# One last chain block and its hand-over to the experts in another order, with TensorE repeats, and a first expert part of 21 tiles

## The edit

- The first part's windows go from 6 to 7, which makes 21 tiles of it and 50 of the second part.
- In window 15, TensorE repeats a product of `ident` with 512 columns of `w_proj` (`keep_busy`): eight times ahead of window 14's attention output, four times behind the late chunks 4 and 5, eight times behind window 14's turn, and twice ahead of the last sums of y. The results are overwritten. Window 14's router product moves from window 15 to behind the last y products; the late chunks 6 and 7 are summed together, behind `y_near`.
- On TensorE, ScalarE and VectorE the first seven or eight expert steps stand in another order against attention, turn, router and counts; one or two more of them stand ahead of the last count.
- GpSimd issues 15 sort DMAs in window 15, where it issued 13.
- VectorE makes the fill addresses right behind the last `ends`, and the rest of the second table is spread over four steps.
- SyncE issues three weight loads and five row loads ahead of y's store, and the fills behind the weights of tile 16, ahead of those of tiles 17 to 20; four, not five, weight loads of the second part stand ahead of its rows.

```diff
...
 MT = NT + E
 REGION = NT * P + P
 NF = NT + E - 1
-WA = 6
+WA = 7
 TA = -(-(WA * TW * P - E * (P - 1)) // P)
 LN_EPS, RMS_EPS = 1e-5, 1e-6
 
...
         gate_up_we = sb("gate_up_we", [P, E, 2, I])
         down_we = sb("down_we", [P, IC, E, D])
         NR, NX, NV, NG, NH, NO = 32, 4, 24, 6, 3, 12
-        PE_TAIL, ACT_TAIL, DVE_TAIL = 6, 4, 6
+        PE_TAIL, ACT_TAIL, DVE_TAIL = 7, 6, 8
         w_tile = [sb(f"w_tile{n}", [P, I + IC * P]) for n in range(NG)]
         xs_t = [sb(f"xs_t{n}", [P, P]) for n in range(NX)]
         silu = two("silu", [P, IC * P])
...
 
         def finish_sync(eng):
 
-            fill_regions(eng)
-            for tile in range(TA, TA + NG - 1):
+            for tile in range(TA, TA + 4):
                 load_weights(eng, tile)
             eng.wait_ge(s_sorted, 16 * (NT - WA * TW))
             eng.wait_ge(s_pad, 16 * (1 + E))
             for tile in range(TA, TA + NG):
                 load_rows(eng, tile)
+            load_weights(eng, TA + NG - 2)
             for tile in range(TA, NF):
                 if tile + NG < NF:
                     load_rows(eng, tile + NG)
...
                 after(eng, s_xturn, tile)
                 after(eng, s_up, tile - NX)
                 A(xs_t[tile % NX][:, :], turn_ps(tile)[:, 0:P], ACT.Copy).then_inc(s_xt, 1)
-            tile = step - 1
-            if 0 <= tile < NF:
-                after(eng, s_sum, tile)
-                after(eng, s_var, tile - 2)
-                A(res2_sq[tile % 2][:, :], res2[tile % NV][:, :], ACT.Square, scale=D ** -0.5,
-                  accum_out=var2[:, tile:tile + 1]).then_inc(s_var, 1)
+            def squares():
+                tile = step - 1
+                if 0 <= tile < NF:
+                    after(eng, s_sum, tile)
+                    after(eng, s_var, tile - 2)
+                    A(res2_sq[tile % 2][:, :], res2[tile % NV][:, :], ACT.Square, scale=D ** -0.5,
+                      accum_out=var2[:, tile:tile + 1]).then_inc(s_var, 1)
+
+            if step >= TA:
+                squares()
             tile = step + 2
             if 0 <= tile < NF:
                 after(eng, s_gate, tile)
                 after(eng, s_hid, tile - 2)
                 A(silu[tile % 2][:, :], g_ps(tile)[:, 0:IC * P], ACT.Silu).then_inc(s_silu, 1)
+            if step < TA:
+                squares()
 
         roots = [0] + list(range(TA - 4, NF - 3, 3)) + [NF - 2, NF - 1, NF]
         root_of = {tile: n for n in range(len(roots) - 1) for tile in range(roots[n], roots[n + 1])}
...
             for n in range(TA, NV):
                 v.memset(res2[n][:, D:D + 1], (LN_EPS * D) ** 0.5)
             for n, step in enumerate(range(DVE_TAIL, NF + 1)):
-                if n < 3:
-                    table_b(eng, 6 * n, 6 * n + 6)
                 expert_dve(eng, step)
+                if n < 4:
+                    table_b(eng, (7, 9, 13, 15)[n], (9, 13, 15, n_table_b)[n])
 
         def pads(eng):
 
...
             for n in range(TA):
                 v.memset(res2[n][:, D:D + 1], (LN_EPS * D) ** 0.5)
 
-        def centre_down(eng):
+        w_down = down_we[:, :, :, :].rearrange("p c e d -> p (c e) d")
+
+        def down_means(eng):
 
             v = nc.vector
-            w_down = down_we[:, :, :, :].rearrange("p c e d -> p (c e) d")
             eng.wait_ge(s_wdown, 16)
             v.tensor_reduce(down_mean, w_down, AX, ALU.add).then_inc(s_wmean, 1)
             eng.wait_ge(s_wmean, 1)
             v.tensor_scalar(down_mean, down_mean, 1.0 / D, None, ALU.mult).then_inc(s_wmean, 1)
+
+        def centre_down(eng):
+
+            v = nc.vector
             eng.wait_ge(s_wmean, 2)
             v.tensor_tensor(w_down, w_down, down_mean.unsqueeze(2).to_broadcast([P, IC * E, D]), ALU.subtract) \
                 .then_inc(s_wmean, 1)
...
                 b.wait(act, "y_sq", win)
                 b.step("ms", win, go)
 
+            def keep_busy(n, times):
+
+                def go():
+                    for _ in range(times):
+                        i = mm(y_ps[0], ident[:, :], w_proj[:, 0:4, :], start=True, stop=True, skip_group_check=True)
+                    return i
+                b.step(f"warm{n}", w, go)
+
             def late_chunks(label, first, last):
 
                 out = y_ps[w % 2 if b.last else p % 2].rearrange("p (n c) -> p c n", c=NCH)[:, first:last, :]
...
                 b.wait(act, "y_sq", w - 2)
                 b.wait(dve, "y_n7", w - 2)
                 y_chunks(w, 0)
+                b.wait(dve, "y_n7", p)
+
+                keep_busy(0, 8)
                 attention(p)
                 late_chunks("y1", 4, 6)
-                late_chunks("y1_6", 6, 7)
+                keep_busy(1, 4)
                 turn(p)
-                router(p)
+                keep_busy(2, 8)
                 return
 
             if b.tail:
-                late_chunks("y1_7", 7, 8)
                 b.wait(dve, "y_prod3", p)
-                y_deltas()
+                y_deltas("y_near")
+                late_chunks("y", 6, 8)
+                router(o)
+                keep_busy(3, 2)
                 y_sums(p, post_ps[:, 0:2 * T])
                 if not b.dry:
                     b.wait(act, "d_keep7", p)
...
                 residual(p)
                 if not b.dry:
                     expert_pe(b.eng, -1)
+                count(NW - 3)
+                if not b.dry:
                     expert_pe(b.eng, 0)
-                attention(p)
-                if not b.dry:
-                    expert_pe(b.eng, 1)
-                count(NW - 3)
-                if not b.dry:
-                    expert_pe(b.eng, 2)
-                turn(p)
-                if not b.dry:
-                    expert_pe(b.eng, 3)
                 b.wait(dve, "before", NW - 3)
                 b.wait(dve, "ends", NW - 3)
                 count(NW - 2)
+                if not b.dry:
+                    expert_pe(b.eng, 1)
+                attention(p)
+                if not b.dry:
+                    expert_pe(b.eng, 2)
+                    expert_pe(b.eng, 3)
+                    expert_pe(b.eng, 4)
+                turn(p)
+                if not b.dry:
+                    expert_pe(b.eng, 5)
                 router(p)
                 if not b.dry:
-                    expert_pe(b.eng, 4)
-                    expert_pe(b.eng, 5)
+                    expert_pe(b.eng, 6)
                 b.wait(dve, "before", NW - 2)
                 b.wait(dve, "ends", NW - 2)
                 count(NW - 1)
...
                 log_root(p)
                 x1(p)
                 keep(NCH * w + 6)
+                keep(NCH * w + 7)
                 x1_turned(p)
-                keep(NCH * w + 7)
-                router_logits(p)
                 return
 
             if b.tail:
                 y_square()
+                router_logits(o)
                 y_root()
                 if not b.dry:
                     nc.scalar.preload_act_table_set("silu_and_others")
-                    for step in range(-3, 1):
+                    for step in range(-3, 2):
                         expert_act(b.eng, step)
                 variance(p)
                 b.step("ln_ln", p, lambda: A(rstd[:, :], var[:, :], ACT.Copy, bias=LN_EPS, scale=1.0 / D))
                 if not b.dry:
-                    expert_act(b.eng, 1)
+                    expert_act(b.eng, 2)
+                    expert_act(b.eng, 3)
                 x1(p)
                 if not b.dry:
-                    expert_act(b.eng, 2)
+                    expert_act(b.eng, 4)
                 x1_turned(p)
                 if not b.dry:
-                    expert_act(b.eng, 3)
+                    expert_act(b.eng, 5)
                 router_logits(p)
                 return
 
...
                 q_times_s(w, 1)
                 sort_to(w0 + 2, w0 + 4)
                 q_times_s(w, 2)
-                sort_to(w0 + 4, w0 + 6)
+                sort_to(w0 + 4, w0 + 7)
                 q_times_s(w, 3)
-                sort_to(w0 + 6, w0 + 8)
+                sort_to(w0 + 7, w0 + 10)
                 q_times_s(w, 4)
-                sort_to(w0 + 8, w0 + 10)
+                sort_to(w0 + 10, w0 + 12)
                 context(p)
                 q_times_s(w, 5)
-                sort_to(w0 + 10, w0 + 12)
+                sort_to(w0 + 12, w0 + 15)
                 q_times_s(w, 6)
-                sort_to(w0 + 12, w0 + 13)
                 return
 
             if b.tail:
-                w0 = SORTED[w - 1] + 13
+                w0 = SORTED[w - 1] + 15
                 q_times_s(p, NCH - 1)
                 sort_to(w0, w0 + 10)
                 context(p)
-                sort_to(w0 + 10, w0 + 14)
+                sort_to(w0 + 10, w0 + 13)
                 b.wait(act, "ln_ln", p)
                 mul("ln_r", p, rstd[:, :], rstd[:, :], minus_half[:, :].to_broadcast([P, TW]), ALU.pow)
-                for win in range((w0 + 14) // TW, NW):
```

(64 more changed lines are left out.)

## The computation

```python
def reference(x, ...):                                   # x: 16 x 512 x 128
    x = layernorm(x + attn(x))
    return layernorm(x + ffn(x))

def attn(x):                                             # 16 heads of 8 channels
    q, k, v, gate = x @ Wq.T, x @ Wk.T, x @ Wv.T, x @ Wg.T
    beta = sigmoid(x @ Wb.T); alpha = exp(-exp(A_log) * softplus(x @ Wa.T + dt_bias))
    q, k = unit length for each head; q = q / sqrt(8)
    for t in range(512):                                 # the chain, one state S for each head
        S = S * alpha[t]
        S = S + outer(k[t], (v[t] - k[t] @ S) * beta[t])
        y[t] = q[t] @ S
    return (rmsnorm(y) * norm_w * silu(gate)) @ Wo.T + bo

def ffn(x):                                              # 8 experts of 352, the best one for each token
    e = argmax(x @ router_w.T)
    return (silu(x @ gate_w[e].T) * (x @ up_w[e].T)) @ down_w[e].T
```

## Where the time went without the edit

| what | value |
|---|---|
| median of three runs | 818.64 us |
| the profiled execution's own time | 817.57 us |
| its span | 815.8 us |
| granted TensorE clock, mean | 0.921 |
| PE busy | 684.4 us (84%) |
| DVE busy | 606.1 us (74%) |
| POOL busy | 653.5 us (80%) |
| ACT busy | 411.7 us (50%) |
| DMA rate, mean | 119 GB/s |

### One profiled run, no edit

How to read it: one execution, slowest core, us unless ns; L and a number is a source line. 1 busy time by engine, 2 the same in 40 slices (tenths; PEclk the granted TensorE clock), 3 DMA queues, 4 the chain that set the end, 5 groups by cost and what they waited for, 6 DMA issues and landing times.

```text
span 815.8 us, 13705 instructions
## 1 busy us (share of the span) xinstructions
PE 684.4 (84%) x3545; PEld 509.5 (62%) x3545; DVE 606.1 (74%) x1554; ACT 411.7 (50%) x1281; POOL 653.5 (80%) x800
## 2 busy tenths in 40 slices
PE   8679788898999989889999895886695878899990
PEld 3436365575765756657556574565574877899990
DVE  3899999999999999999999999897521522333330
ACT  6636555556556565565646652332121344555560
POOL 2989999999999999999999999885566255655564
PEclk9989999999999999999999997787595989999995
DMA  6723234233432334333442331173452355557630
GB/s 167 211 70 94 82 103 120 78 82 96 116 111 82 94 95 133 83 90 86 113 118 69 98 85 49 49 252 98 142 164 78 115 194 180 198 196 236 223 109 11
DMA packets 135917, 97.27 MB, mean 119 GB/s; under 512 B 95630, under 2 KB 110225, under 8 KB 135714
## 3 DMA queue, kind: packets, MB, share of 16 engines
q1 hardware_dynamic: 130514, 87.55, 36.1%
q0 software_dynamic: 4320, 8.43, 3.2%
q10 hardware_dynamic: 1008, 0.43, 0.2%
HBM read 39.80 MB, written 31.43 MB: 87 GB/s over the span
## 4 chain that ended last, share of the span: by engine, by line
DVE 43%; PE 22%; POOL 17%; issue 8%; another core or an unknown queue 4%; ACT 3%; DMA 1%; DVEq 0%; ACTq 0%; POOLq 0%
PE banks L432 10%; DVE banks L1817 8%; DVE upd L1805 7%; DVE banks L1791 6%; DVE prod L1775 5%; POOL q_prod L1255 4%; DVE banks L1801 4%; DVE mix L1795 4%; PE banks L445 4%; DVE upd L1786 3%; POOL u L1255 2%; PE banks L654 2%; POOL solve L1255 2%; PE banks L424 2%
## 5 line engine op out<-in xcount | busy, mean ns | idle before, releaser
L1255 POOL TENSOR_TENSOR q_prod<-s_keep,q_gam 128x512 f32<-128x512 f32 x128 | 139.8, 1097 | 11.5 <-ACT s_keep L965 10.9
L707 PE MATMUL banks<-q_prod,ident 128*128 128x256 f32 x496 | 117.4, 391 | 21.6 <-POOL q_prod L1255 21.5
L965 ACT ACTIVATE s_keep<-banks 128x128 f32<-128x128 f32 x128 | 49.9, 390 | 169.5 <-DVE upd L1805 165.7
L542 DVE TENSOR_TENSOR hid<-banks,silu 128x384 f32<-128x384 f32 x71 | 39.6, 558 | 124.5 <-issue 47.3
L432 PE MATMUL banks<-xs_t,w_tile 128*128 128x128 f32 x852 | 115.4, 287 | 18.2 <-ACT xs_t L462 8.7
L707 PEld LDWEIGHTS banks<-q_prod,ident 128*128 128x128 f32 x496 | 94.5, 195 | 46.1 <-POOL q_prod L1255 33.3
L432 PEld LDWEIGHTS banks<-xs_t,w_tile 128*128 128x128 f32 x852 | 106.6, 200 | 24.2 <-ACT xs_t L462 12.2
L1817 DVE TENSOR_REDUCE banks<-upd 128x128 f32<-128x640 f32 x127 | 105.1, 828 | 7.6 <-DVE upd L1805 0.5
L1791 DVE TENSOR_REDUCE banks<-prod 128x64 f32<-128x576 f32 x128 | 93.8, 733 | 0.0
L1775 DVE TENSOR_TENSOR prod<-banks,k_gam 128x512 f32<-128x512 f32 x128 | 88.4, 690 | 2.9
L1805 DVE TENSOR_TENSOR upd<-banks,k_end 128x512 f32<-128x512 f32 x127 | 87.7, 691 | 1.8
(11 more groups left out here) (214 smaller groups left out, 1473.5 us busy)
## 6 DMA issues: line engine op xcount, KB each, us to landing
w_tile<-gate_up_we SPq DMA_DIRECT2D x71, 352.0 KB
xs<-x_sorted SPq DMA_DIRECT2D x71, 64.5 KB, 2.4
x_ct<-in_x_ct SPq DMA_DIRECT2D x16, 256.0 KB, 2.9
k_dram<-kq_s SPq DMA_DIRECT2D x16, 256.0 KB, 2.9
q_dram<-kq_s SPq DMA_DIRECT2D x16, 256.0 KB, 3.6
out<-v_s SPq DMA_DIRECT2D x16, 256.0 KB, 2.7
out<-beta SPq DMA_DIRECT2D x16, 256.0 KB, 2.6
k_h<-k_dram SPq DMA_DIRECT2D x16, 256.0 KB
```

The costliest lines, as they stand in the source:

```text
L707: i = mm(out, ident[:, :], q_prod[m][:, :, d, :], start=(m == 0 and d == 0), stop=(d == DH - 1), skip_group_check=True)
L1255: b.step(label, win, lambda: tt(out, x, y, op))
```

## On the chip

Slower: a run takes 1.1% more time than it did.

| | before | after |
|---|---|---|
| median of ten runs | 817.99 us | 826.27 us |
| lowest to highest | 814.97 to 820.0 | 823.51 to 830.3 |
| ratio, 95% interval | | 1.0108 [1.0086, 1.0131] |
| the profiled execution's own time, its span | 817.57, 815.8 us | 827.22, 825.3 us |
| granted TensorE clock, mean | 0.921 | 0.927 |

The account below looks back on a forecast made before the run. No engine was taken as full; the last window's path to the experts over all engines bounds the time. Gains of 5.6 + 2 + 2 + 1.5 = 11 us took 818.6 to 807.5 us, range 794 to 818.

Parts of the forecast that it names:

- The repeats hold the clock, net 2 us gained.: Window 15 on TensorE: repeated matmuls keep the clock up, speeding last y products and late chunks; net gain 2 us.
- The number of tiles itself changes no work.: First expert part growing to 21 tiles: no change in work from the tile count itself, so no time counted.
- No bare wait at the hand-over, 5.6 us, and 2 us of clock.: TensorE between first and second expert parts: its 5.58 us wait goes, and 2 us more from the clock staying up.
- The stretch in which all engines crawl may shorten by 1.5 us.: The 13.12 us from 612.47 when all engines run slowly: the new order might shorten it, counted as 1.5 us.
- The other side.: Slower case, 828 us: repeats late at half clock (14 us), y 8 later, crawl 5 longer, half the hand-over gain; slower 0.11.

## Afterwards

### Why the prediction was wrong

The forecast was 807.5 us, 11 us faster; the kernel takes 826.3 us against 818.0. The main cause is two costs, both in what the change does, and both counted as nothing or as a gain: the TensorE repeats, and the outputs that a first part of 21 tiles puts off. With the repeats taken out the kernel took 820.4 us, 5.9 less. With the first part back at 17 tiles it took 821.2 us; with 21 tiles, but the norms and scatters of the outputs begun four steps earlier, at the step where they began before, 819.0 us. With repeats and 21 tiles both taken back it took 817.1 us, 0.9979 [0.9950, 1.0009] of the time before.

- **"The repeats hold the clock, net 2 us gained."** This step failed most. They hold the clock while they run: 1.00 granted from 560 to 580 us against 0.59, and the last y products took 2.32 us against 4.45. But TensorE works in order, and the repeats stand in line. Eight run 7.03 us ahead of window 14's attention, on which the copies of the last states and VectorE's last products wait. Eight more run 7.03 us right ahead of the last y products, whose input was there 7 us earlier. Without any of them these products took 4.64 us at half the clock and started 9.2 us sooner behind window 14's normed y, and the last normed y came 5.7 us sooner. The prediction set the length of the repeats against the clock and noted that they start early if the turn does, but it put no time to when the input of the products would be ready. It was ready just as the repeats began. The clock did not last either: behind the last repeats TensorE waited 1.54 us for ScalarE, the sums of the squared y then took 2.93 us against 2.00 before, and from 590 to 600 us 0.56 was granted against 0.79. The Trainium skill, "TensorE: Matmul & The Clock Gate", section "Why this matters for your kernels", advises against longer idle gaps in TensorE between runs of matmuls. The trace agrees as to the clock under the repeats and not as to the time: filling the gap would be a gain here only if nothing that the end depends on came to stand behind the filling.
- **"The number of tiles itself changes no work."** True of the work, false of its order. The outputs of the experts are first normed and scattered at the step that turns the first rows of the second part, so four tiles more mean that GpSimd and ScalarE start four steps later and catch up longer. While they do, three tiles take 7.9 us instead of 6.6. Behind the hand-over to the second part TensorE waited 13.2 us for ScalarE instead of 8.7, and 7.5 when the outputs began earlier.
- **"No bare wait at the hand-over, 5.6 us, and 2 us of clock."** The gain was there, and smaller: waits of 1.13 and 1.79 us in place of 5.58, and twelve matmuls behind it in 1.51 us in place of 2.77. With 17 tiles and the new order the wait was 3.65 us. The prediction put the late rows down to the eight fills. In the trace of before the fills ended at 651.10, and five weight loads, the last at 657.48, stood between them and the rows at 658.25. Five stand there in the changed kernel too, and the last of them waited for tile 18's up products until 669.3 us, with the last sort DMA issued at 650.78. Whether putting the rows first would close the gap was not tried.
- **"The stretch in which all engines crawl may shorten by 1.5 us."** It grew from 16.9 to 23.6 us of the chain of waits. It lasts as long as GpSimd issues indirect DMAs back to back, about 3 us more, and the earlier count of window 14 had made one run of 19 where runs of 16 and 4 had stood. When the run was held back until the last router was through, its logits came 28.4 us behind the last normed y instead of 47.8, and the crawl went along with the run. Attention put 4.6 us earlier gained nothing (828.0 us), because the run began 4.6 us earlier too, and the copy that the router needs, which had still come under the run at 625.84, now came 3.5 us behind its end, at 631.30.
- **The other side.** 828 us was named as the strongest way to slower, with the repeats first in it. Its time is near the measured one, in part by luck. The crawl grew by 6.7 us where it said 5. But the repeats ran at full clock, 7.03 us and not 14, they put y back by 5.7 us and not 8, and the outputs put off are not in it.

What the new order is worth without the two costs is read from the profile without repeats and with 17 tiles: the last normed y comes 5.3 us sooner behind window 14's (30.7 against 36.0), the last places 6.0 us later behind that (52.7 against 46.7), the second part 5.3 us sooner behind the places (20.7 against 26.0). This sums to 4.6 us, but the profiled execution, 814.0 us, is one of the shorter ones of a kernel whose median is 817.1, and the medians show 0.2% with an interval that holds zero. Of the 6.0 us, 3.8 are the three DMAs by which the run of sort DMAs is longer (23.8 us against 20.0), and most of the rest is its later start behind the last normed y. This third cost of the change no run took back; the other two stretches make up for it.

### What to carry to other kernels

Before filling an idle TensorE to keep its clock, look at when the input of the next needed matmul arrives: here fillers, one of which ended 7 us behind that moment, cost 5.9 us more than the clock that they held gave back. When a first stage grows, look at what is only begun when it ends, here norms and scatters. Lay long runs of indirect DMAs where no chain of short hand-offs between engines has to get through, or count the run's length as the price of that chain.
